# Recommendation network: the bottom network's layer 0 blocks go to two PSUM banks instead of an SBUF tile

**Profile.** How to read it: one execution, slowest core, us unless ns; L and a number is a source line. 1 busy time by engine, 2 the same in 40 slices (tenths; PEclk the granted TensorE clock), 3 DMA queues, 4 the chain that set the end, 5 groups by cost and what they waited for, 6 DMA issues and landing times.

```text
span 987.2 us, 13898 instructions
## 1 busy us (share of the span) xinstructions
PE 448.2 (45%) x5827; PEld 321.1 (33%) x5827; DVE 233.0 (24%) x640; ACT 189.5 (19%) x509; POOL 401.1 (41%) x426
## 2 busy tenths in 40 slices
PE   7751151624425161523517162351715244177787
PEld 3430020513214051412405051240514133165664
DVE  6600130402112040312204031220403022055542
ACT  5400020302011030302103030210303021044523
POOL 6777227072542707163361706336171634500000
PEclk9975575756657575755757575575757557577999
DMA  5122001020110202010110101011020101100000
GB/s 168 23 27 26 12 9 26 3 26 10 18 18 11 26 3 27 7 23 14 14 23 5 26 6 23 14 14 23 5 27 6 24 13 15 22 3 1 3 1 0
DMA packets 15895, 18.30 MB, mean 19 GB/s; under 512 B 7614, under 2 KB 8894, under 8 KB 15695
## 3 DMA queue, kind: packets, MB, share of 16 engines
q0 software_dynamic: 13312, 13.66, 10.6%
q1 hardware_dynamic: 2524, 3.72, 1.2%
HBM read 17.34 MB, written 0.01 MB: 18 GB/s over the span
## 4 chain that ended last, share of the span: by engine, by line
another core or an unknown queue 61%; PE 23%; ACT 10%; issue 3%; DVE 3%; DMA 0%; ACTq 0%; SPq 0%; DVEq 0%
PE l_bank L469 11%; ACT Zs L280 7%; PE l_bank L409 3%; PE l_bank L393 2%; PE l_bank L466 2%; PE l_bank L399 1%; PE l_bank L423 1%; ACT TT L636 1%; PE z_bank L455 1%; PE l_bank L507 1%; PE tr_bank L351 1%; DVE TT L853 1%; ACT hidden L582 0%; ACT hidden_hi L648 0%
## 5 line engine op out<-in xcount | busy, mean ns | idle before, releaser
L320 POOL DMA_INDIRECT emb<-table,stage x390 | 374.3, 960 | 424.1 <-DVE stage L802 309.2
L455 PE MATMUL z_bank<-TT 64*27 64x26 f32 x3840 | 127.5, 217 | 403.5 <-issue 388.4
L455 PEld LDWEIGHTS z_bank<-TT 64*27 64x27 f32 x3840 | 89.2, 132 | 442.9 <-issue 442.9
L254 DVE COPY Zs<-z_bank 27x112 f32<-27x112 f32 (+3 forms) x272 | 88.2, 324 | 498.7 <-remote 488.6
L280 ACT ACTIVATE Zs<-z_bank 27x112 f32<-27x112 f32 (+3 forms) x272 | 91.6, 337 | 552.8 <-remote 535.2
L469 PE MATMUL l_bank<-Zs,tw_sb 128*128 128x128 f32 x840 | 117.1, 298 | 0.0
L469 PEld LDWEIGHTS l_bank<-Zs,tw_sb 128*128 128x128 f32 x840 | 112.6, 215 | 0.0
L853 DVE COPY TT<-tr_bank 128x512 f32<-128x512 f32 (+1 forms) x60 | 51.1, 979 | 4.2 <-PE tr_bank L441 3.9
L351 PE MATMUL tr_bank<-idle_operand 128*128 128x512 bf16 x112 | 46.9, 590 | 0.0
L864 DVE BATCH_NORM_STATS2 stats_t<-h_block 128x128 f32 x60 | 17.7, 294 | 123.8 <-ACT hidden_hi L648 123.8
L441 PE MATMUL tr_bank<-ident,emb 128*128 128x128 f32 x195 | 30.8, 284 | 35.1 <-DVE TT L853 28.8
(11 more groups left out here) (120 smaller groups left out, 282.5 us busy)
## 6 DMA issues: line engine op xcount, KB each, us to landing
emb<-table,stage POOLq DMA_INDIRECT x416
tw_sb<-tw0x SPq DMA_DIRECT2D x1, 1792.0 KB
bw_sb<-bw SPq DMA_DIRECT2D x1, 512.0 KB
tw_sb<-tw SPq DMA_DIRECT2D x1, 512.0 KB
twx_sb<-twx SPq DMA_DIRECT2D x1, 256.0 KB
idx_raw<-idx SPq DMA_DIRECT2D x1, 169.0 KB, 3.0
bw_sb<-bw SPq DMA_DIRECT2D x2, 64.0 KB
hidden<-dense_t SPq DMA_DIRECT2D x1, 104.0 KB
```

Of the source, the lines that this page charges most:

```text
L254: last = copy(dst, src[:, :, ZC * q:ZC * q + w])
L320: pool.indirect_dma_start(out=emb[:, s, k, h, :], out_offset=None, in_=table, in_offset=bass.IndirectOffsetOnAxis(ap=stage[:, s, col:col + ...
L455: mm = nc.tensor.matmul(bank[QUAD * j:QUAD * j + V, x * ZM:(x + 1) * ZM], one, one[:, 1:V], start=True, stop=True)
```

**Starting point.**

| what | value |
| --- | --- |
| device time, median of 3 | 589.19 us |
| profiled execution's own time (its span) | 987.2 us |
| PE busy | 448.2 us (45%) |
| POOL (GpSimd) busy | 401.1 us (41%) |
| DVE busy | 233.0 us (24%) |
| ACT busy | 189.5 us (19%) |
| gathers of the first 15 parts, L320 | x390, 960 ns mean |
| chain that ended last: "another core or an unknown queue" | 61% |
| granted clock, 15 to 35 us | 1.00 |

**Task.**

```
x = dense_inputs                                   # (2048, 13)
for W, b, g, be in bot:                            # 512, 256, 64
    x = _bn(relu(x @ W + b), g, be)
embs = vmap(lambda tbl, idx: tbl[idx])(emb_tables, sparse_inputs)
T = concatenate([embs, x[:, None, :]], axis=1)     # (2048, 27, 64)
Z = einsum('bnd,bmd->bnm', T, T)
R = concatenate([x, Z[:, iu, ju]], axis=1)         # 64 + 351
h = R
for W, b, g, be in top:                            # 512, 256, 1
    h = _bn(relu(h @ W + b), g, be)
return sigmoid(h)
```

**Patch.** ACT writes the float32 copy of each bottom layer 0 block to `z_bank[0]` or `z_bank[1]`, two PSUM banks that the kernel uses first in the loop over parts. DVE's `bn_stats` and subtraction read it there. `h0_part` becomes an SBUF tile of its own, of the same size as it was. Order, waits and arithmetic are as before.

```diff
-        h0_block = sb("h0_block", [P, 2, CHUNK])
-        h0_part = h0_block[:, 0, :].rearrange("p (k b) -> p k b", k=K0)
+        h0_part = sb("h0_part", [P, K0, 2 * UNIT])
...
+        h0_block = [z_bank[0], z_bank[1]]
...
-                nc.scalar.activation(h0_block[:, n % 2, :], bank, ACT.Relu,
+                nc.scalar.activation(h0_block[n % 2][:, :], bank, ACT.Relu,
                                      bias=bias).then_inc(relu_done["bot", 0], 1)
...
-                nc.vector.bn_stats(stats["bot", 0][:, o, ch, :], h0_block[:, n % 2, :])
+                nc.vector.bn_stats(stats["bot", 0][:, o, ch, :], h0_block[n % 2][:, :])
                 dve.wait_ge(h0_hi, n + 1)
                 cols = slice(ch * CHUNK, (ch + 1) * CHUNK)
-                nc.vector.tensor_tensor(hidden0["lo"][:, o, cols], h0_block[:, n % 2, :],
+                nc.vector.tensor_tensor(hidden0["lo"][:, o, cols], h0_block[n % 2][:, :],
                                         hidden0["hi"][:, o, cols], ALU.subtract).then_inc(h0_lo["bot"], 1)
```

**After the run.** New time over old: 0.9903, so faster.

The kernel after takes 583.06 us (median of four runs, 582.38 to 583.49) where the kernel before took 589.06 us in the same comparison: the medians are 6.0 us apart, and the ratio is 0.9903 with a 95% interval of 0.9886 to 0.992. In two further sets of runs, beside the experiments, the kernel before took 588.31 us (14 runs) and 589.07 us (8 runs), so the gain is 5.3 to 6.0 us.

What follows compares the result with a forecast made beforehand. The prediction took POOL's issue of 416 gathers to bound the kernel; 589.2 us less 6.0 us, for twelve to thirteen gathers no longer stretched during layer 0, gave 583.2 us, with a range of 581.5 to 588.0 us.

Steps and rivals of the forecast that it cites:

- POOL bounds the timed run: Whole kernel: POOL's 416 gathers at a period of 1.25 us need about 520 us, in about 580 to 590 us.
- The subtraction stretches a gather, bn_stats does not: Bottom layer 0: the subtraction reading two SBUF tiles stretches twelve to thirteen gathers by 0.41 to 0.51 us each; bn_stats none.
- The sum: Whole kernel: 589.2 us less 6.0 us of gather stretching in layer 0 gives 583.2 us, all on the path.
- No cost on DVE or ACT: Layer 0 blocks: DVE's and ACT's own durations change by under 0.1 us a block; PE paces, layer 0 keeps its length.
- The way to a slower kernel: Layer 0: PSUM accesses outgrow the slack, 16 blocks each cost POOL 0.15 us more, 591.6 us; chance of slower 0.05.

**Why the prediction was right.**

**The main cause.** The subtraction that makes the low part read two SBUF tiles, and while it ran it held up GpSimd's issue of gathers, which is what the whole kernel waits for. With one operand in PSUM it does not. The kernel after with the subtraction's operand alone put back in SBUF took 589.14 us; the kernel before with that operand alone moved to PSUM took 583.55 us; the full change took 583.06 us and the kernel before 589.06 us. So the move of this one operand is the gain, within what these runs can tell (about 1 us), and ACT's destination and the source of bn_stats are bystanders.

**POOL bounds the timed run: right.** It was argued from 416 gathers at 1.25 us, against a profiled execution of 987.2 us in which POOL stood idle for 32 us at a time. The profile after, with a span of 581.0 us, shows POOL without a wait for a slot and on 66% of the chain that ended last (the chain of work followed back from the last instruction), with another 22% of issue. The bottom network is through at 81 us, as estimated: the first copy of transposed embeddings starts at 81.12 us, the next row numbers are staged at 84.59 us, and POOL takes them up with its gather at 102.36 us, with no wait. Making layer 0 longer by 3.4 us with a second subtraction from PSUM left the time at 583.04 us, so layer 0 has room; POOL has none, as the same doubling from SBUF, which stretches the gathers, took 592.70 us.

**The subtraction stretches a gather, bn_stats does not: right.** It was read from one gather beside a bn_stats at 0.94 us and one under a subtraction at 1.41 us. The first reading was thinner than it said: that gather started at 15.17 us, and a subtraction that had begun at 14.56 us ran until 15.24 us, so the gather was not beside a bn_stats alone. The runs made up for it. With bn_stats reading SBUF and the subtraction reading PSUM, every gather during the 16 blocks took 0.94 us, give or take 0.01. With two subtractions from SBUF per block gathers took 1.49 us and came every 1.80 us, for 592.70 us. By the Trainium skill's page "SBUF — State Buffer", section "SBUF: two separate sides", VectorE and GpSimd share one pair of SBUF ports, and a VectorE instruction with two SBUF inputs takes that pair, against a GpSimd operation that reads SBUF; by "GPSIMD Engine Reference", section "Key points", two SBUF inputs are one of the two cases of contention. The runs agree with both, where a gather counts as reading SBUF for its offsets (`stage`): two SBUF inputs cost a gather 0.46 us, one SBUF input and one in PSUM cost it nothing. Which of the gather's accesses is held is not shown. The first section also has whichever of the two starts first hold the pair for its whole instruction while the other is fully blocked. There the runs differ, and they decide: a held gather ended 0.82 us after the subtraction, less than the 0.94 us of an undisturbed one, and a subtraction that began inside a gather took its usual 0.67 us.

**The sum: right, but its fit to a tenth is partly luck.** The prediction took off 6.0 us for twelve to thirteen gathers stretched by 0.41 to 0.51 us. In the kernel before there are thirteen, and their surplus over 0.94 us does add up to 6.0 us; the prediction also said that one follows each subtraction, but there are 16 subtractions, and the gathers at 12.68, 13.92 and 15.17 us took 0.94 us. The measured medians differ by 6.0 us, with 4.7 to 6.7 us as the interval of the ratio and 5.3 us against another set of runs of the kernel before. In the trace it shows as 26 gathers from 5 to 36 us where there were 21.

How the end follows can't be seen in the profiled execution of the kernel before, which is far too long. It can be seen with the subtraction's operand alone put back in SBUF: the last gather starts at 529.28 us where in the kernel after it starts at 523.74 us, 5.5 us later, but the span is 6.5 us longer. The other 1.0 us lies behind the last gather (58.2 us to the end, 57.3 us in the kernel after) and comes for the most part from TensorE's granted clock. From 10 to 15 us behind the last gather's start it was 1.00 in the kernel after and 0.66 with the operand put back, so part of the time at the lower of its two levels, 1.2 GHz in place of 2.4; a group of 28 matmuls on the chain took 1.53 us in the one and 2.63 us in the other. First the kernel after, then the other (us of PE, PEld, DVE, ACT and POOL, granted clock, DMA; then the pieces of the chain):

```profile
533.74:538.74 5.00, 3.93 (x65) 3.62 (x65) 0.96 (x6) 1.93 (x9) 0.00 (x0) 1.00 0.00 0
...
535.25 1.53 PE l_bank L507 x28
...
539.28:544.28 5.00, 4.62 (x49) 4.43 (x49) 0.07 (x1) 0.51 (x2) 0.00 (x0) 0.66 0.00 0
...
540.10 2.63 PE l_bank L508 x28
```

In both kernels PE had waited 2.7 us for ACT just before this group; why the clock fell in one of them alone stays open. The prediction had no term for it, and whether the timed runs of the kernel before have it is not shown.

**No cost on DVE or ACT: right.** The subtraction went from 674 to 672 ns, bn_stats from 693 to 697 ns, ACT's second ReLU from 681 to 656 ns, each far inside the 0.1 us allowed, and PE's 27.7 us for 32 matmuls went on pacing the blocks. The way to a slower kernel, PSUM accesses that outgrow the slack, therefore did not open; even 3.4 us more of layer 0 would not have shown.

**What missed was in the expectations of two experiments.** Both issued the subtraction twice, and for both the durations of neighbouring DVE instructions were added up, though they overlap: three of them took 1.80 us a block and not 2.04 us. Doubling the subtraction from SBUF thus took 592.70 us and not 594 us or more.

**What to carry to other kernels.**

Where GpSimd issues the gathers and their issue is the path, look for gathers whose duration grows in step with a VectorE instruction: here 1.40 us against 0.94 us under a two-input SBUF subtraction. Moving one operand of that instruction to an idle PSUM bank frees GpSimd even if the instruction itself gets no faster. And when a profiled execution is far longer than the timed run, count the work of each engine at its undisturbed rate before believing its idle time: POOL's 416 gathers at 1.25 us gave the bound that the 987 us span hid.

**What the runs showed of the hardware that was not expected.**

- A gather needs what the subtraction holds only for a moment near its start. The held gathers started 0.01 to 0.30 us after a subtraction's start and ended 0.81 to 0.83 us after its end, while an undisturbed one lasts 0.94 us; so an estimated 0.12 us of it, at most, pass before it is held. A subtraction that begins later costs nothing: in the kernel before the one at 13.27 us began inside the gather that ran from 12.68 to 13.62 us, and the gather took 0.94 us. Nor does a subtraction have to wait for a gather under way: with two subtractions from SBUF the one at 13.02 us began inside the gather that ran from 12.11 to 13.31 us and took its usual 0.67 us.
- The same 0.82 us holds for another VectorE instruction with two SBUF inputs, behind layer 0: in the kernel after a gather ran from 40.74 to 41.99 us, and the last of four such instructions ended at 41.16 us. One case does not fit and stays open: the gather at 39.49 us started together with the first of the four and took 0.94 us.
- The hold makes the two engines fall in step. A held gather ends 0.82 us after the subtraction, and the next one starts 0.30 us later, which is about 0.09 us into the next subtraction. So the gathers come back every 1.71 us, the period of the blocks, instead of 1.25 us, and each loses 0.46 us of the estimated 0.55 us (0.67 + 0.82 - 0.94) that a subtraction can cost.
- ACT's ReLU from one PSUM bank into another took 656 ns, and into SBUF 681 ns.
